# A new order of the steps within an attention group, on all engines

## The edit

The list of steps becomes one flat tuple for a group instead of four slots, one for each key block. In it a score step is always followed by another kind of step; `po` and `pv` of a block stand next to each other; VectorE's part of the projections gets steps of its own (`vl`, `ql`, `kl`), which stand later than `v`, `q` and `k` (the parts of TensorE and ScalarE). `nm`, the negated maxima, stands behind one `mx` step instead of three, so 11 units of the next group are made ahead instead of 10 (`XL`). The tile `ys` has one buffer for a group instead of two.

```diff
--- before.py
+++ after.py
@@ -105,12 +105,11 @@
 
 
     NKG = NK // G
-    slots = [("v", "st", "st", "mx", "po", "st", "mx", "nm", "pv", "st", "mx", "norm"),
-             ("st", "st", "mx", "po", "mx", "st", "o", "pv", "sqr", "mx", "q", "xr"),
-             ("po", "mx", "pv", "st", "mx", "var", "st", "k", "mx"),
-             ("po", "pv", "ln", "st", "mx", "rstd", "st", "den", "mx", "x", "mx", "y")]
-    XL = [what for slot in slots for what in slot if what in ("mx", "nm")][::-1].index("nm")
-    assert sum(slot.count("mx") for slot in slots) == XG and sum(slot.count("st") for slot in slots) == NKG
+    order = ("v", "st", "mx", "nm", "vl", "st", "mx", "po", "pv", "norm", "st", "mx", "st", "mx", "q", "st", "mx", "st",
+             "po", "pv", "o", "mx", "ql", "st", "k", "mx", "kl", "st", "sqr", "xr", "po", "pv", "mx", "st", "mx", "st",
+             "po", "pv", "ln", "var", "mx", "st", "den", "mx", "rstd", "x", "y", "mx")
+    XL = order[order.index("nm"):].count("mx")
+    assert order.count("mx") == XG and order.count("st") == NKG and order.count("po") == order.count("pv") == NI
 
     with ExitStack() as ctx:
         def sb(name, shape, dt=F32):
@@ -166,7 +165,7 @@
         ones = sb("ones", [P, L])
         probs = sb("probs", [P, probs_at[NI]])
         rden = sb("rden", [P, T])
-        ys = sb("ys", [P, 2, G, T])
+        ys = sb("ys", [P, G, T])
         mx = sb("mx", [P, H * NI])
         nm = sb("nm", [P, 2, R * NI], F32R)
         nmT = sb("nmT", [2 * R * NI, P], F32R)
@@ -276,14 +275,18 @@
             seq = []
             nx = XG + XL
             nk = len(item_of[0])
-            for m, (g, j) in enumerate(groups):
-                for what in slots[j]:
+            for g in range(G):
+                sums = 0
+                for what in order:
                     if what == "st":
                         if nk < NK or left:
                             seq.append((what, nk))
                         nk += 1
-                    elif what in ("po", "pv"):
-                        seq.append((what, m))
+                    elif what == "po":
+                        seq.append((what, g * NI + sums))
+                    elif what == "pv":
+                        seq.append((what, g * NI + sums))
+                        sums += 1
                     elif what in ("ln", "den", "y"):
                         seq.append((what, g))
                     elif what == "mx":
@@ -293,10 +296,10 @@
                     elif what == "nm":
                         if g == 0 or left:
                             seq.append((what, g + 1))
-                    elif what == "v":
+                    elif what in ("v", "vl"):
                         if g == 0 and left:
                             seq.append((what, 1))
-                    elif what in ("q", "k"):
+                    elif what in ("q", "ql", "k", "kl"):
                         if left > g:
                             seq.append((what, G + 1 if g == 0 else 2 * G))
                     elif what == "x":
@@ -635,7 +638,7 @@
                 mm(bank_b[:], center[:], x_lo[:, 1, :], start=False, stop=False)
                 wait(pe, s_y, G * (n + 1))
                 for g in range(G):
-                    last = mm(bank_b[:], wvo[:, g, :], ys[:, par, g, :], start=False, stop=(g == G - 1))
+                    last = mm(bank_b[:], wvo[:, g, :], ys[:, g, :], start=False, stop=(g == G - 1))
                 last.then_inc(s_o, 1)
 
             def var(n):
@@ -1081,13 +1084,13 @@
                 for what, k in steps(before, left):
                     if what == "st" and isinstance(b, int):
                         mlp_weights(b, k - len(item_of[0]))
-                    elif what == "v":
+                    elif what == "vl":
                         v_evac(b + 1, 1 - par)
                     elif what == "x":
                         round_x(b + 2)
-                    elif what == "q":
+                    elif what == "ql":
                         q_evac(b + k // G, k % G)
-                    elif what == "k":
+                    elif what == "kl":
                         k_evac(b + k // G, par if k // G == 2 else 1 - par, k % G)
                     elif what == "norm":
                         first_norm(b - 1)
@@ -1101,8 +1104,8 @@
             def normalise(b, g, par):
                 wait(dve, s_pv, NP * b + NI * (g + 1))
                 wait(dve, s_rden, G * b + g + 1)
-                wait(dve, s_o, b - 1)
-                V.tensor_tensor(ys[:, par, g, :], bank_y[:], rden[:], ALU.mult).then_inc(s_y, 1)
+                wait(dve, s_o, b)
+                V.tensor_tensor(ys[:, g, :], bank_y[:], rden[:], ALU.mult).then_inc(s_y, 1)
 
             def first_norm(n):
                 wait(dve, s_rstd, n + 1)
```

## What the kernel has to compute

```python
def attention(x, wq, wk_down, wv_down, wk_up, wv_up, wo):      # x: (16, 512, 128), 8 heads, 2 key groups of 4 heads
    q = (x @ wq).reshape(Bq, Tq, N_KV, N_REP, HEAD_DIM)
    k_lat = (x @ wk_down).reshape(Bq, Tq, N_KV, D_LAT)          # D_LAT = 32
    v_lat = (x @ wv_down).reshape(Bq, Tq, N_KV, D_LAT)
    k = jnp.einsum('bkhl,ld->bkhd', k_lat, wk_up)
    v = jnp.einsum('bkhl,ld->bkhd', v_lat, wv_up)
    scores = jnp.einsum('bqhrd,bkhd->bhrqk', q, k) * scale
    probs = jax.nn.softmax(jnp.where(causal, scores, lowest), axis=-1)
    y = jnp.einsum('bhrqk,bkhd->bqhrd', probs, v)
    return y.reshape(Bq, Tq, N_HEADS * HEAD_DIM) @ wo

def ffn(x, ...):                                                # 128 -> 512 -> 512 -> 512 -> 128
    h = silu(tlin(x, w1)) * tlin(x, w2)
    h = gelu(tlin(h, h1))
    h = gelu(tlin(h, h2))
    return tlin(h, w3)

x = layernorm(x + attention(x, ...))
x = layernorm(x + ffn(x, ...))
```

## Baseline

| | |
|---|---|
| time, median of 3 runs (range) | 1025.99 us (1024.93 to 1026.13) |
| the profiled execution, its time and its span | 1025.78 us, 1024.1 us |
| busy over the span: TensorE, VectorE, ScalarE, GpSimd | 940.4, 675.1, 568.9, 292.7 us |
| busy from 300 to 580 us: TensorE, VectorE, ScalarE, GpSimd | 262.55, 192.52, 154.89, 80.48 us of 280 |
| granted TensorE clock, from 300 to 580 us | 0.97 of full speed |
| VectorE waiting for ScalarE's high part, 100 to 580 us: keys, queries | 29.7, 13.2 us |
| one batch of attention, start of the same step to its next start | 33.6 us |

### Profiler output for the unedited kernel

The page is one execution under the profiler, slowest core; times in us unless marked ns, Lnnn a source line. Parts: engine busy times, 40 slices in busy tenths (PEclk is TensorE's granted clock), DMA queues, the critical chain, the costliest instruction groups (busy, mean ns, idle before and its releaser), DMA issues.

```text
span 1024.1 us, 18267 instructions
## 1 busy us (share of the span) xinstructions
PE 940.4 (92%) x5058; PEld 568.5 (56%) x5058; DVE 675.1 (66%) x2352; ACT 568.9 (56%) x997; POOL 292.7 (29%) x572
## 2 busy tenths in 40 slices
PE   5689899999999999999999978999999999999995
PEld 4343444444444444444444325777777777777773
DVE  3878866766766576667666813577777767666663
ACT  1044555556465556555554555666666666666662
POOL 1012323222332233232323222233333333333331
PEclk8578999999999999999999998999999999999997
DMA  4132232223222221223131100000000000000000
GB/s 136 41 112 54 80 75 57 66 52 75 62 52 63 66 70 44 71 61 76 39 77 43 43 2 0 1 12 11 10 10 10 10 10 11 20 10 10 11 11 21
DMA packets 30189, 43.10 MB, mean 42 GB/s; under 512 B 9648, under 2 KB 10800, under 8 KB 29872
## 3 DMA queue, kind: packets, MB, share of 16 engines
q1 hardware_dynamic: 30128, 42.46, 16.0%
HBM read 12.54 MB, written 4.19 MB: 16 GB/s over the span
## 4 chain that ended last, share of the span: by engine, by line
issue 45%; PE 25%; POOL 21%; DVE 4%; ACT 3%; POOLq 1%; DMA 0%; SPq 0%; DVEq 0%; ACTq 0%
POOL qs L471 6%; POOL probs L436 5%; PE bank_pv L659 4%; PE bank_pv L660 4%; POOL newton_t L467 2%; PE bank_pv L585 2%; POOL gate L434 2%; PE bank_max L550 2%; PE bank_pv L596 2%; PE bank_s L575 2%; POOL sq_lo L428 2%; PE bank_a L496 2%; POOL x_lo L449 2%; POOL x_lo L445 2%; PE bank_a L498 1%
## 5 line engine op out<-in xcount | busy, mean ns | idle before, releaser
L787 ACT ACTIVATE probs<-bank_s 128x512 f32<-128x512 f32 (+1 forms) x352 | 187.0, 557 | 220.0 <-PE bank_s L575 217.4
L978 DVE CUSTOM_DVE_ANT_0 bank_max<-bank_max,max_mask 128x384 f32<-128x384 f32 (+3 forms) x512 | 244.7, 508 | 88.5 <-issue 83.1
L659 PE MATMUL bank_pv<-qs,h_hi 128*128 128x512 f32 x512 | 206.8, 404 | 2.3 <-POOL qs L471 1.1
L660 PE MATMUL bank_pv<-qs,h_hi 128*128 128x512 f32 x512 | 203.2, 397 | 0.0
L550 PE MATMUL bank_max<-ks,qs 96*128 96x256 f32 (+2 forms) x512 | 171.6, 378 | 27.0 <-DVE mx L978 26.0
L575 PE MATMUL bank_s<-qs,ks 98*128 98x512 f32 (+1 forms) x352 | 153.5, 447 | 8.8 <-ACT probs L787 5.9
L550 PEld LDWEIGHTS bank_max<-ks,qs 96*128 96x128 f32 x512 | 95.7, 199 | 109.2 <-DVE mx L978 84.7
L434 POOL TENSOR_TENSOR gate<-mean_of 128x1 f32<-128x1 f32 x128 | 26.0, 203 | 388.8 <-ACT probs L787 388.8
L575 PEld LDWEIGHTS bank_s<-qs,ks 98*128 98x128 f32 x352 | 67.3, 196 | 116.2 <-ACT probs L787 63.9
L854 ACT ACTIVATE tmp<-bank_pv,sh 128x512 f32<-128x512 f32 x128 | 88.2, 689 | 76.2 <-PE bank_pv L660 54.6
L659 PEld LDWEIGHTS bank_pv<-qs,h_hi 128*128 128x128 f32 x512 | 97.1, 190 | 34.6 <-POOL qs L471 11.1
(11 more groups left out here) (158 smaller groups left out, 1394.1 us busy)
## 6 DMA issues: line engine op xcount, KB each, us to landing
qs<-q_hi SPq DMA_DIRECT2D x256, 64.0 KB, 2.0
x_f<-xT_dram SPq DMA_DIRECT2D x32, 256.0 KB, 2.8
qs<-q_lo SPq DMA_DIRECT2D x128, 64.0 KB, 2.0
out_dram<-tmp SPq DMA_DIRECT2D x16, 256.0 KB, 2.0
qs<-nmT SPq DMA_DIRECT2D x64, 8.0 KB, 1.9
tmp<-h1T_dram SPq DMA_DIRECT2D x1, 1024.0 KB, 5.3
tmp<-h2T_dram SPq DMA_DIRECT2D x1, 1024.0 KB, 6.1
tmp<-wqT_dram SPq DMA_DIRECT2D x1, 512.0 KB, 3.4
```

Of the source, the lines that this page charges most:

```text
L659: mm(dst, w_hi, m_hi, start=start, stop=False)
L660: return mm(dst, w_hi, m_lo, start=False, stop=stop)
L787: A(probs_of(j)[:, h:h + n, :], bank_s[k % 2][:, 0:n * width_of[j]].rearrange("p (h t) -> p h t", h=n), ACT.Exp).then_inc(s_exp, 1)
L978: last = V.tensor_tensor_reduce(scores, scores, max_mask[:, T - width:T], 1.0, LOWEST, ALU.add, ALU.max, mx[:, at:at + 1])
```

## Forecast, written ahead of the run

TensorE, with holes waiting on VectorE, was taken to pace the attention half; -1.2 - 2.3 + 2.4 = -1.1 us a batch, kept as -0.8, gave -12 us over 15 batches: 1014 us, range 999 to 1031 us.

## Measured

The kernel now needs 0.54% more time.

The changed kernel takes 1031.96 us (median; 1029.74 to 1035.26) against 1026.13 us of the kernel before on the same chip: ratio 1.0054, interval 1.0034 to 1.0075. It is slower by about 5.8 us.

A forecast was written before the change was run, and what follows sets the result against it.

The forecast's parts named there:

- values right behind key sums: Attention half, TensorE: following key sums takes 0.24 us against 0.33 us back to a score; six splits save about 1.2 us a batch.
- smaller holes in front of the maxima: TensorE's waits before row maxima: VectorE no longer waits for ScalarE's rounding, so some 2.3 of about 3.8 us a batch go.
- the late queries: Before the keys' projection: low part behind a maximum unit needs 1.63 us, TensorE covers about 0.45; 2.4 us a batch added.
- 0.8 us of gain: Per batch, kept instead of the summed -1.1 us because the queries' stacking DMAs start later and are needed earlier.
- TensorE paces the attention and its holes are waits for VectorE: Attention half: TensorE is nearly always occupied, its holes are program-order waits on VectorE, about 3.8 us a batch.
- The strongest way to the other side: Old holes return through queries' DMA chain or border maxima; batch grows 0.2 to 0.6 us, about 1033 us; slower 0.26.

## Looking back

### Why the prediction was wrong

The prediction was 1014 us, in a range of 999 to 1031 us, and faster with 0.66. The kernel takes 1031.96 us, 0.54% more than before. The prediction had added up, for a batch, 1.2 us saved by values right behind key sums, 2.3 us saved by smaller holes in front of the maxima, and 2.4 us lost by the late queries, and had kept 0.8 us of gain.

**The main cause of the slower kernel.** VectorE makes the low part of the queries one maximum unit too late. In the new order TensorE issues that unit, then one score, and then needs the low part for the keys' projection, twice a batch; VectorE must first see the unit's matmul end, reduce it, and then make the low part. The projection starts 1.43 us behind the score. With that one step moved ahead of the unit and all else as changed, the distance is 0.23 us and the kernel takes 1008.20 us, 24 us less than the changed kernel and 19 us less than the one before. In the old order, with the keys' and the values' part late in both kernels, the late place of the queries' part made a kernel 28.6 us slower than before (1055.49 us) that was 2.0 us faster without it (1023.86 us). The prediction had this cost; the holes that were to go in return did not go (the step that failed, below). What stays open: with all three parts of VectorE back where ScalarE's parts stand, the new order took 1033.60 us (interval of the ratio to before 0.9992 to 1.0072), though TensorE no longer waits for the queries there. Its one trace, of its slowest execution, points to the keys' part, for whose high part VectorE then stands up to 1.84 us, but that part was not moved back alone.

**TensorE paces the attention and its holes are waits for VectorE: right.** The kernel without the wait for the queries' low part (1008.20 us), and the one with a smaller wait for the maxima (1016.65 us), were both faster than the changed kernel. Busy time would have misled: TensorE's fell from 940.4 to 905.1 us while the kernel became slower. The Trainium skill warns of it in its own terms (Perfetto Trace Analysis, Identifying the Most-Contended Engine: matmul busy time is not a good measure of how close a kernel is to the roofline, because pipelined instructions look smaller in the trace); these two traces agree in so far as the smaller busy time belongs to the slower kernel.

**Values right behind key sums save 1.2 us a batch: right.** Alone, in the old order, this took 16.5 us off (1010.43 us), 1.03 us for each of 16 batches; a batch at the full clock without a return of the loop became 1.69 us shorter (33.69 to 32.00 us). The prediction took it for the way in and out of matmuls with 32 columns of weights: leaving them for a score took 0.33 us where going on to the values took 0.24 us. The Trainium skill gives a reason (TensorEngine Tiling (Array Packing), Key Properties: changing the tiling mode drains the engine); the 16.5 us agree with it, though no run here separates a drain from other costs of the switch.

**The late queries add 2.4 us a batch: right in kind and size.** From score to projection the trace has 1.43 - 0.24 = 1.19 us more than before, twice. Taking them away shortened a batch by 33.43 - 31.63 = 1.80 us; the other 0.6 us went into new waits, 0.56 us for the DMA of the queries and 0.17 us for GpSimd.

**2.3 of the 3.8 us of holes a batch go, because VectorE no longer stands waiting for ScalarE: this is the step that failed.** Take batches at the full clock without a return of the loop. The new order made them 0.26 us shorter (33.69 to 33.43 us). The sums beside values were worth 1.69 us there and the late queries cost 1.80 us; if these add up, all the rest was worth 0.4 us and not 2.3. The step took an idle VectorE for the cause of its late maxima. In the old order, with the keys' and the values' part later and nothing else changed, VectorE's wait for the keys' high part was gone (29.7 us before), and TensorE's wait for the maxima was 17.7 us where it had been 18.6; the kernel gained 2 us. Between the maxima behind a projection VectorE still has the keys' low part to make, 0.68 us, and TensorE issues units faster than VectorE reduces them with that in between, so the distance of 0.97 us from one start to the next became one of 0.94 us a unit later.

In the changed kernel the recorded waits for maxima did not shrink but doubled, from 18.6 to 36.4 us between 100 and 580 us. Some 14 us of these are twelve waits of about 1.15 us at the border behind a batch's first group, where the rounding of x and the normalisation stand before a unit that TensorE needs (1.50 us from a score to the next maxima), and 8.6 us are five waits of 1.72 us behind returns of the loop. With both steps behind the last unit the kernel took 1016.65 us. The prediction had left the border out of its sum but for one phrase, and the returns altogether.

**The strongest way to the other side, about 1033 us with the old holes coming back at the border or through the queries' DMA chain: in part what happened**, and it had been given 0.26. The holes at the border came; the DMA chain did not matter in the changed kernel (one wait of 1.0 us). That the number came within 1.1 us is luck in part: this way had the batch grow by 0.2 to 0.6 us, while one without a return at the full clock shrank by 0.26 us, and the time came from the batches with a return of the loop (0.70 us more each, five of them) and from the clock, neither of which it named.

**The sum.** Sums beside values took off 16.5 us and the late parts added 28.6 us, each alone in the old order; together +12.1 us. The measured change is +5.8 us. The difference of about -6 us is left for the scores one by one, the unit more made ahead, and how the parts act on each other; none of these was run alone, so its make-up is not shown.

### What to carry to other kernels

When a step of a shared list is moved later for one engine, look for who needs it, and count what that engine must finish first: the low part that TensorE needed one short step later cost 1.19 us each time, and one place in the list was worth 24 us here. Idle time of an engine in front of its late work is not yet the cause of the lateness: in the old order, removing the 29.7 us that VectorE stood before the keys' part gave 2 us, and the work in between stayed. Put each part of a reordering on the chip by itself: this one held a gain of 16.5 us and a loss of 28.6 us, and showed 5.8.

### What the runs showed of the hardware that was not expected

**The loop's return.** VectorE stands still for 1.9 to 2.2 us at its first step after each of the five returns of the batch loop, in both kernels. Before, that step was the copy of the values; after, it is the first maximum unit, and TensorE then waits for a maximum unit behind it. The timeline of VectorE after:

```profile
277.75 0.06 DVE L976 MEMSET gate<- 128x1 f32 x1 [1.93 <-issue]
277.79 0.70 DVE L981 CUSTOM_DVE_ANT_0 bank_max<-bank_max,max_mask 128x512 f32<-128x512 f32 x1
```

and what TensorE did meanwhile:

```profile
278.95 0.33 PE L578 MATMUL bank_s<-qs,ks 98*128 98x384 f32 x1
281.00 0.51 PE L553 MATMUL bank_max<-ks,qs 96*128 96x256 f32 x2 [1.72 <-DVE mx L981]
```

From score to maxima it is 2.05 us here and 0.25 us in a batch without a return (528.99 to 529.24). A batch with a return and the full clock takes 34.86 us before (384.48 to 419.34) and 35.56 us after (463.50 to 499.06), while one without is 0.26 us shorter after. Against the kernel before, five returns add 3.5 us (0.70 us each) and take back what the other batches gain; this is read from the two traces and no run tested it. The Trainium skill states that a taken branch can force a fetch of instructions before execution goes on (Runtime: NRT & Kernel Launch, Instruction fetch mechanics); the stops agree in place, but no run here shows a fetch as their cause.

**The clock.** Behind the hole that ends at 331.40 us the granted TensorE clock falls to half, the 1.2 GHz level, and the key sums of one block take 1.94 us at 332.12 us against 1.07 us at 313.43 us. The same hole before 511.13 us is followed by no such fall. The stretches at half clock add up to 31 us between 100 and 590 us in the trace before and 27 us after, but they do not cost the same: a batch with a return takes 35.50 us with one of them and 34.86 us without before (244.60 to 280.10, 384.48 to 419.34), 37.11 us and 35.56 us after (319.33 to 356.43, 463.50 to 499.06). In the two profiled executions, which lie 3.9 us apart, the batches with such stretches lose some 2.5 us more after than before, an estimate from all such batches of the two traces between 140 and 590 us; other executions may differ. In the kernel with the queries' part earlier the stretches are 44 us, which may be why it gained 24 us where 1.80 us a batch would make 27 in 15 batches.
